# One scan of two elements per state for half 0 of an LSTM cell, and a moved low-weight product

## The chip, the cores and the metric

The kernel runs on one core of a Trainium2 chip. The metric is device time in microseconds. The kernel before takes 479.79 us, the median of 3 runs (479.72 to 480.76).

## What is computed

An LSTM over 256 time steps with batch 8 and 256 hidden units adds its hidden states to x; then a layer with weights modulated by the condition is added:

```python
def step(carry, xw_t):                       # xw = x @ Wx + b
    prev_h, prev_c = carry
    a = xw_t + prev_h @ Wh
    i = sigmoid(a[:, :H]);  f = sigmoid(a[:, H:2*H])
    o = sigmoid(a[:, 2*H:3*H]);  g = tanh(a[:, 3*H:])
    next_c = f * prev_c + i * g
    next_h = o * tanh(next_c)
x = x + lstm(x, cond, Wx, Wh, b)             # h0 = cond, c0 = 0
ys = cond / sqrt(256)
d = rsqrt(einsum('bi,io->bo', ys * ys, W1 * W1) + 1e-8)
x = x + einsum('bsi,io->bso', x * ys[:, None, :], W1) * d[:, None, :]
```

## The kernel before, in words

The hidden units lie on the 128 partitions, in two halves (`h` 0 and 1); the batch of 8 is the free dimension, so the arrays of a step are 128 x 8. Steps `t` = 1 to 255 follow one another strictly, in 16 blocks `n` of 16 positions `s`. The four gates I, G, F, O of a half are PSUM regions that hold a whole block; x @ Wx and the bias of block n+1 are put in while block n runs (`side` on TensorE, lists `X_AT` and `BIAS_AT`).

`h @ Wh` is made of fp16 pieces: h = `H_hi` + `H_lo`, Wh = `wh_hi` + `wh_lo`. Each gate and half takes six products: `hi` (H_hi x wh_hi) and `low_weight` (H_hi x wh_lo) for both rows k, `lo` (H_lo x wh_hi) for k = 0, and `last_product` (H_lo x wh_hi, k = 1), which closes the sum; 48 products in a step. Their order is written out by hand in `recurrence`. It holds waits for `hi_made[0]`, `hi_made[1]`, `lo_made[0]` and `lo_made[1]`, the vector engine's results of the step before; the products between two waits are what TensorE can do meanwhile. Counted from the start of a step: 9 products need only H_hi of half 0, 6 more need H_hi of half 1, then `lo(F)` twice and `low_weight(G)`, `low_weight(I)` of half 0, and behind the wait on `lo_made[1]` the last products of F (both halves), then the rest of G and I of half 0, eleven products of G and I of half 1, and twelve of O.

ScalarE takes per step, in this order: sigmoid of F half 0, sigmoid of F half 1 (line 346), tanh of I and G together for half 0, then half 1 (line 350); then for each half sigmoid of O (line 354) and tanh of the cell (line 358). The sigmoid of i is made of a tanh: the weights of i are halved, and the scan works on a state of twice the cell.

The vector engine takes `kept` (f times the old cell, lines 506 and 509), `cell` (line 522: a `tensor_tensor_scan` of three positions per state, 24 for the 8 states; by multiply and add in sequence it makes (tanh_i + 1) * g + kept), `H_hi` (line 531), the full hidden state (line 536), and `H_lo` (line 549, for half 1 a scan on line 544). Side work of the block stands at the end of a step. `FILL` puts empty engine instructions behind certain steps.

Before the steps the largest weight is found (`widest`, line 454, `row_max`, line 469), turned by TensorE (line 1012), made a power of two, and Wh is split into wh_hi and wh_lo.

## Time and profile before

| | before |
|---|---|
| median of 3 runs | 479.79 us (479.72 to 480.76) |
| the profiled execution, its own time | 479.69 us |
| its span | 477.9 us |
| TensorE matmul, busy | 460.6 us (96%) |
| weight loads, busy | 420.0 us (88%) |
| vector engine | 382.1 us (80%) |
| ScalarE | 270.6 us (57%) |
| granted TensorE clock over the span | 0.999 |

The span is the time from the first to the last instruction of the program; the time of the execution is 1.8 us longer. Busy times count overlapping records once. A matmul record runs from its start to the modelled end of its pass, so several matmuls overlap.

### The profile page before, as it was taken

Reading aid. Unit: us, or ns where it says so; the run is one execution under the profiler, and the core shown is the slowest. Engines: PE = TensorE matmul, PEld = TensorE weight load, DVE = VectorE, ACT = ScalarE, POOL = GpSimd, SP = SyncE. Lnnn points to the kernel's source line nnn. Section 1 sums busy time; section 2 is a strip of 40 time slices with the busy share of each in tenths; the row PEclk is TensorE's granted clock in tenths of the full one; section 3 lists DMA queues with packets and bytes.
Section 4 is the critical chain, followed back from the end, with each engine's and each line's share of the span. In section 5 each row is a group of like instructions: output and inputs, shape, how many; then the busy total and the mean of one; then the engine's idle time right before and its main releaser. Section 6 shows DMA issues by size and latency. Waiting matters only on the chain.

```text
span 477.9 us, 31908 instructions
## 1 busy us (share of the span) xinstructions
PE 460.6 (96%) x13131; PEld 420.0 (88%) x13144; DVE 382.1 (80%) x2796; ACT 270.6 (57%) x2122; POOL 7.3 (2%) x19
## 2 busy tenths in 40 slices
PE   8999999999999999999999999999999999999986
PEld 5988989889898898989889898998989889898885
DVE  6788788887787887788887787887788887787886
ACT  3656565565655656565565655656565565655553
POOL 6000000000000000000000000000000000000000
PEclk9999999999999999999999999999999999999999
DMA  7000010000000001010000001001010000000000
GB/s 232 15 5 5 3 27 5 15 16 4 26 5 26 4 5 27 3 27 4 14 16 4 26 5 27 3 5 27 3 27 4 16 15 4 15 5 16 3 5 25
DMA packets 5954, 8.62 MB, mean 18 GB/s; under 512 B 656, under 2 KB 5040, under 8 KB 5808
## 3 DMA queue, kind: packets, MB, share of 16 engines
q1 hardware_dynamic: 5600, 6.42, 4.6%
q8 instruction: 103, 1.69, 1.4%
q14 instruction: 43, 0.35, 0.2%
q10 hardware_dynamic: 208, 0.15, 0.1%
HBM read 4.48 MB, written 2.10 MB: 14 GB/s over the span
## 4 chain that ended last, share of the span: by engine, by line
PE 89%; DVE 4%; ACT 4%; issue 1%; DMA 1%; SPq 0%; DVEq 0%
PE ig_ps L892 33%; PE fo_ps L892 20%; PE ig_ps L792 10%; PE f_ps L892 7%; PE ig_ps L897 5%; PE fo_ps L792 4%; PE side_ps L810 3%; PE f_ps L792 2%; DVE H_hi L531 2%; ACT scan_in L350 1%; PE f_ps L897 1%; PE fo_ps L897 1%; DMA wh_sb<-in_L_cond_Wh_dram 1%; ACT so L354 1%; PE ig_ps L804 1%
## 5 line engine op out<-in xcount | busy, mean ns | idle before, releaser
L892 PE MATMUL ig_ps<-H_hi,wh_hi 128*128 128x32 f16 x2550 | 243.6, 180 | 0.0
L892 PE MATMUL ig_ps<-H_hi,wh_lo 128*128 128x32 f16 x2550 | 242.8, 180 | 0.0
L892 PE MATMUL fo_ps<-H_hi,wh_hi 128*128 128x32 f16 x1020 | 158.3, 186 | 10.9 <-DVE H_hi L531 7.7
L892 PEld LDWEIGHTS ig_ps<-H_hi,wh_hi 128*128 128x128 f16 x2550 | 166.6, 96 | 0.0
L892 PEld LDWEIGHTS ig_ps<-H_hi,wh_lo 128*128 128x128 f16 x2550 | 155.5, 96 | 0.0
L892 PE MATMUL fo_ps<-H_hi,wh_lo 128*128 128x32 f16 x1020 | 151.7, 180 | 0.0
L892 PE MATMUL ig_ps<-H_lo,wh_hi 128*128 128x32 f16 x1275 | 147.6, 176 | 0.0
L346 ACT ACTIVATE forget<-fo_ps 128x8 f32<-128x8 f32 x255 | 45.3, 178 | 174.1 <-PE fo_ps L897 174.1
L897 PE MATMUL ig_ps<-H_lo,wh_hi 128*128 128x8 f16 x1275 | 140.8, 167 | 0.0
L892 PEld LDWEIGHTS fo_ps<-H_hi,wh_hi 128*128 128x128 f16 x1020 | 84.4, 95 | 47.4 <-DVE H_hi L531 40.9
L350 ACT ACTIVATE scan_in<-ig_ps 128x16 f32<-128x16 f32 x510 | 99.7, 195 | 18.2
L506 DVE TENSOR_TENSOR scan_in<-forget,ig_ps 128x8 f32<-128x8 f32 x240 | 39.8, 166 | 75.2 <-ACT forget L346 74.8
L892 PE MATMUL f_ps<-H_hi,wh_hi 128*128 128x32 f16 x510 | 91.6, 180 | 0.0
L892 PE MATMUL f_ps<-H_hi,wh_lo 128*128 128x32 f16 x510 | 91.6, 180 | 0.0
L892 PE MATMUL fo_ps<-H_lo,wh_hi 128*128 128x32 f16 x510 | 89.8, 176 | 0.0
L892 PEld LDWEIGHTS fo_ps<-H_hi,wh_lo 128*128 128x128 f16 x1020 | 88.5, 98 | 0.1
L897 PEld LDWEIGHTS ig_ps<-H_lo,wh_hi 128*128 128x128 f16 x1275 | 85.9, 96 | 0.0
L892 PEld LDWEIGHTS ig_ps<-H_lo,wh_hi 128*128 128x128 f16 x1275 | 85.7, 96 | 0.0
L897 PE MATMUL fo_ps<-H_lo,wh_hi 128*128 128x8 f16 x510 | 85.3, 167 | 0.0
L792 PE MATMUL ig_ps<-XT,wx_sb 128*128 128x128 f32 x320 | 72.7, 313 | 0.0
L522 DVE TENSOR_TENSOR_SCAN ig_ps<-scan_in 128x24 f32<-128x24 f32 x320 | 69.1, 217 | 0.0
L544 DVE TENSOR_TENSOR_SCAN H_lo<-state_in,H_hi 128x24 f16<-128x24 f32 x255 | 53.0, 208 | 0.0
(150 smaller groups left out, 1185.3 us busy)
## 6 DMA issues: line engine op xcount, KB each, us to landing
out_dram<-o_sb SPq DMA_DIRECT2D x16, 128.0 KB, 2.3
x_in<-in_x_dram SPq DMA_DIRECT2D x15, 128.0 KB, 2.7
wh_sb<-in_L_cond_Wh_dram SPq DMA_DIRECT2D x4, 256.0 KB, 4.2
wx_sb<-in_L_cond_Wx_dram SPq DMA_DIRECT2D x2, 512.0 KB, 7.1
...
bias_rows<-in_L_cond_b_dram ACTq DMA_DIRECT2D x3, 4.0 KB
cond_sb<-in_cond_dram ACTq DMA_DIRECT2D x1, 8.0 KB
```

Of the source, the lines that this page charges most:

```text
L346: nc.scalar.activation(forget[r][:, h], gate_f(q, h)[:, s, :], ACT.Sigmoid, scale=unscale_reg).then_inc(forget_ready[h], 1)
L350: nc.scalar.activation(gates_of(scan_in[r], h), ig_ps[q][h][:, 0:2, s, :], ACT.Tanh, scale=unscale_reg).then_inc(cell1_terms if h == 1 els ...
L354: ins = nc.scalar.activation(so[r][h], o_at(q, h)[:, s, :], ACT.Sigmoid, scale=unscale_reg)
L506: nc.vector.tensor_tensor(slot(scan_in[r][:, 0, 1], 2), forget[r][:, 0], slot(old[0], 2), ALU.mult).then_inc(kept0_ready, 1)
L522: nc.vector.tensor_tensor_scan(cell_at(t, h), scan_in[r][:, h, 0], scan_in[r][:, h, 1], 0.0, ALU.mult, ALU.add).then_inc(c_ready[h], 1)
L531: nc.vector.tensor_tensor(H_hi[h][:, w, w, :], so[r][h], tc[r][h], ALU.mult).then_inc(hi_made[h], 1)
L544: nc.vector.tensor_tensor_scan(H_lo1[:, w, w].rearrange("p s i -> p (s i)"), state_in[t % 2][:], H_hi1[:, w, w].rearrange("p s i -> p (s i ...
L792: return nc.tensor.matmul(to.rearrange("p t s -> p (t s)"), wx_sb[:, k, cols], XT[:, XT_BUFS - 1 if n == 0 and gate == F else n % XT_BUFS, ...
L804: return nc.tensor.matmul(flat[:, cut:], bias_scaled[:], bias_sel[:, row, cut:], start=False, stop=True, skip_group_check=True)
L810: return nc.tensor.matmul(y_ps[:, cols], Z[:, k], w1_sb[:, k, cols], start=(k == 0), stop=(k == KC - 1))
L892: return nc.tensor.matmul(to[:, window, :], w[:, k, cols], part[k][:, s % WIN], start=False, stop=True, skip_group_check=True)
L897: return nc.tensor.matmul(to[:, s, :], wh_hi[:, 1, cols], H_lo[1][:, s % WIN, s % WIN], start=False, stop=True, skip_group_check=True)
```

## The change

- Half 0 of i is a true sigmoid. Its sum moves to the PSUM tensor `f1_ps`, beside f of half 1, and one ScalarE instruction takes the sigmoid of both (16 columns). g of half 0 gets a tanh of its own (8 columns). i of half 0 is no longer halved in Wx, Wh, h0 and the bias.
- The scan of half 0 has two positions per state (16 in all): the first sets i, the second makes g * i + kept. Its state is the cell itself, so its tanh has a scale of 1. Half 1 stays as it was.
- `recurrence`: behind `lo_made[1]` come the last products of F of both halves, then those of I of half 0, and then `low_weight(G)`, `lo(G)` and the last product of G. `low_weight(G, 0, 1)` stood ahead of the wait.
- The x and bias products of i half 0 stand at other positions of the block; the vector engine clears two parts of `f1_ps` instead of one.
- Wh comes in two transfers of 512 KB instead of four of 256 KB, with two reductions of 1024 columns instead of four of 512. The splits of i's weights are one instruction per half. `FILL` changes at steps 0 and 10.

The diff, cut to its core:

```diff
-FILL = {0: 3, 10: 3, 19: 7, 29: 13, 39: 8, 49: 8, 59: 9, 69: 8, 79: 13, 89: 6, 99: 5, 109: 13, 119: 8, 129: 7, 139: 9, 149: 8, 159: 13, 169: 6, 179: 5, 189: 13, 199: 8, 209: 7, 219: 9, 229: 8, 239: 13, 249: 10}
+FILL = {10: 4, 19: 7, 29: 13, 39: 8, 49: 8, 59: 9, 69: 8, 79: 13, 89: 6, 99: 5, 109: 13, 119: 8, 129: 7, 139: 9, 149: 8, 159: 13, 169: 6, 179: 5, 189: 13, 199: 8, 209: 7, 219: 9, 229: 8, 239: 13, 249: 10}
...
-        forget = [sb(f"forget{q}", [P, KC, N]) for q in range(2)]
+        forget0 = [sb(f"forget0{q}", [P, N]) for q in range(2)]
+        half0 = [sb(f"half0{q}", [P, 3, 2 * N]) for q in range(2)]
...
+        def cell_slot(t, h):
+            return cell_at(t, h)[:, 1:2 * N:2] if h == 0 else slot(cell_at(t, h), 2)
+
+        CELL_SCALE = (1.0, 0.5)
...
-                for part in range(2):
-                    cols = slice(part * G4 // 2, (part + 1) * G4 // 2)
-                    sp.dma_start(wh_sb[:, k, cols], Wh[k * P:(k + 1) * P, cols]).then_inc(wh_loaded[k][part], 16)
+                sp.dma_start(wh_sb[:, k, :], Wh[k * P:(k + 1) * P, :]).then_inc(wh_loaded[k], 16)
...
+                act.wait_ge(f0_summed, t)
+                nc.scalar.activation(forget0[r][:], gate_f(q, 0)[:, s, :], ACT.Sigmoid,
+                                     scale=unscale_reg).then_inc(forget0_ready, 1)
+                act.wait_ge(f1_i0_summed, t)
+                nc.scalar.activation(half0[r][:, 0:2, 0:2 * N:2], f1_ps[:, q:4:2, s, :], ACT.Sigmoid,
+                                     scale=unscale_reg).then_inc(f1_i0_ready, 1)
+                act.wait_ge(g0_summed, t)
+                nc.scalar.activation(half0[r][:, 2, 1:2 * N:2], ig_ps[q][0][:, 0, s, :], ACT.Tanh,
+                                     scale=unscale_reg).then_inc(g0_ready, 1)
+                act.wait_ge(ig1_summed, t)
+                nc.scalar.activation(gates_of(scan_in[r], 1), ig_ps[q][1][:, 0:2, s, :], ACT.Tanh,
+                                     scale=unscale_reg).then_inc(cell1_terms, 1)
...
-                    nc.scalar.activation(tc[r][h], slot(cell_at(t, h), 2), ACT.Tanh,
-                                         scale=0.5).then_inc(tc_ready[h], 1)
+                    nc.scalar.activation(tc[r][h], cell_slot(t, h), ACT.Tanh,
+                                         scale=CELL_SCALE[h]).then_inc(tc_ready[h], 1)
...
+                if h == 0:
+                    nc.scalar.activation(half0[0][:, 1, 0:2 * N:2], f1_ps[:, 2, 0, :], ACT.Sigmoid)
+                    nc.scalar.activation(half0[0][:, 2, 1:2 * N:2], ig_ps[0][0][:, 0, 0, :], ACT.Tanh).then_inc(g0_ready, 1)
+                else:
+                    nc.scalar.activation(gates_of(scan_in[0], 1), ig_ps[0][1][:, 0:2, 0, :],
+                                         ACT.Tanh).then_inc(cell1_terms, 1)
...
-                nc.scalar.mul(wx_sb[:, k, 0:HID], wx_sb[:, k, 0:HID], 0.5).then_inc(wx_halved[k], 1)
+                nc.scalar.mul(wx_sb[:, k, P:HID], wx_sb[:, k, P:HID], 0.5).then_inc(wx_halved[k], 1)
...
-            nc.scalar.mul(wh_hi[:, :, 0:HID], wh_sb[:, :, 0:HID], scale_i[:]).then_inc(i_hi_ready, 1)
+            nc.scalar.mul(wh_hi[:, :, 0:P], wh_sb[:, :, 0:P], scale_w[:])
+            nc.scalar.mul(wh_hi[:, :, P:HID], wh_sb[:, :, P:HID], scale_i[:]).then_inc(i_hi_ready, 1)
...
+            for q in range(2):
+                nc.vector.memset(half0[q][:], 0.0).then_inc(scan_set, 1)
...
-            for k, part in ((0, 1), (1, 0), (1, 1)):
-                widest(k, part)
-            dve.wait_ge(chunk_max_ready, 2 * KC)
+            for k in range(KC):
+                dve.wait_ge(wh_loaded[k], 16)
+                nc.vector.tensor_reduce(chunk_max[:, k:k + 1], wh_sb[:, k, :], AX.X, ALU.max,
+                                        apply_absolute_value=True).then_inc(chunk_max_ready, 1)
+            dve.wait_ge(chunk_max_ready, KC)
...
-            split_lo(0, i_cols, scale_i)
+            split_lo(0, i0_cols, scale_w)
+            split_lo(0, i1_cols, scale_i)
...
-                old = [cell_at(t - 1, h) for h in HALVES]
-                dve.wait_ge(forget_ready[0], t)
-                nc.vector.tensor_tensor(slot(scan_in[r][:, 0, 1], 2), forget[r][:, 0], slot(old[0], 2),
+                dve.wait_ge(forget0_ready, t)
+                nc.vector.tensor_tensor(half0[r][:, 1, 1:2 * N:2], forget0[r][:], cell_slot(t - 1, 0),
                                         ALU.mult).then_inc(kept0_ready, 1)
-                dve.wait_ge(forget_ready[1], t)
-                nc.vector.tensor_tensor(slot(scan_in[r][:, 1, 1], 2), forget[r][:, 1], slot(old[1], 2),
+                dve.wait_ge(f1_i0_ready, t)
+                nc.vector.tensor_tensor(slot(scan_in[r][:, 1, 1], 2), half0[r][:, 0, 0:2 * N:2], cell_slot(t - 1, 1),
...
+                    nc.vector.tensor_tensor_scan(cell_at(t, 0)[:, 0:2 * N], half0[r][:, 2], half0[r][:, 1], 0.0,
+                                                 ALU.mult, ALU.add).then_inc(c_ready[0], 1)
...
-                    nc.vector.memset(f1_ps[:, 1 - n % 2, part], 0.0).then_inc(f1_zeroed, 1)
+                    nc.vector.memset(f1_ps[:, 1 - n % 2:4:2, part], 0.0).then_inc(f1_zeroed, 1)
...
-                to = (ig_ps[q][h][:, 1], ig_ps[q][h][:, 0], gate_f(q, h), o_at(q, h))[gate]
+                to = (f1_ps[:, 2 + q] if h == 0 else ig_ps[q][1][:, 1], ig_ps[q][h][:, 0], gate_f(q, h), o_at(q, h))[gate]
...
-                return gate == I or (gate == F and h == 0)
-
-            BIAS_AT = {1: (0, I), 2: (0, G), 3: (1, O), 9: (0, F), 10: (0, O), 11: (1, F), 14: (1, I), 15: (1, G)}
-            X_AT = (((0, I, 0),), ((0, I, 1),), ((0, G, 0),), ((0, G, 1),), ((1, O, 0),), ((1, O, 1),),
+                return (h, gate) in ((0, G), (0, F), (1, I))
...
+            BIAS_AT = {1: ((0, G),), 3: ((1, O),), 9: ((0, F),), 10: ((0, O),), 11: ((0, I), (1, F)), 14: ((1, I),), 15: ((1, G),)}
+            X_AT = (((0, G, 0),), ((0, G, 1),), ((1, O, 0),), ((1, O, 1),), ((0, I, 0),), ((0, I, 1),),
...
-                    if s in (6, 7) or BIAS_AT.get(s) == (1, F):
-                        pe.wait_ge(forget_ready[1], n * BT + s)
-                    if n > 0 and s == 6:
+                    if s in (4, 5, 6, 7, 11):
+                        pe.wait_ge(f1_i0_ready, n * BT + s)
+                    if n > 0 and s == 4:
...
-                for gate in (G, I):
-                    low_weight(gate, 0, 1)
+                low_weight(I, 0, 1)
                 pe.wait_ge(lo_made[1], t)
-                for h in HALVES:
-                    last_product(F, h).then_inc(f_summed[h], 1)
-
-                for gate in (G, I):
-                    lo(gate, 0, 0)
-                last_product(G, 0)
-                last_product(I, 0).then_inc(ig_summed[0], 1)
+                last_product(F, 0).then_inc(f0_summed, 1)
+                last_product(F, 1)
+                lo(I, 0, 0)
+                last_product(I, 0).then_inc(f1_i0_summed, 1)
+                low_weight(G, 0, 1)
+                lo(G, 0, 0)
+                last_product(G, 0).then_inc(g0_summed, 1)
...
-                        pe.wait_ge(forget_ready[0], t)
+                        pe.wait_ge(forget0_ready, t)
                     else:
-                        pe.wait_ge(ig0_ready, t + 1)
+                        pe.wait_ge(g0_ready, t + 1)
```

## Rows read from the trace of the kernel before

**Rows 1.** The page, part 1 (busy time) and part 4 (chain that ended last):
```profile
PE 460.6 (96%) x13131; PEld 420.0 (88%) x13144; DVE 382.1 (80%) x2796; ACT 270.6 (57%) x2122; POOL 7.3 (2%) x19
...
PE 89%; DVE 4%; ACT 4%; issue 1%; DMA 1%; SPq 0%; DVEq 0%
```

**Rows 2.** The waits: who waited for whom, us in total, times, longest:
```profile
PEld fo_ps L892 <- DVE H_hi L531: 40.9, 145, 0.5
```

**Rows 3.** Timeline of TensorE's weight loads: start us, us, engine, line:
```profile
231.23 0.10 PEld L897 LDWEIGHTS fo_ps<-H_lo,wh_hi 128*128 128x128 f16 x1
...
231.61 0.12 PEld L897 LDWEIGHTS ig_ps<-H_lo,wh_hi 128*128 128x128 f16 x2
...
232.55 0.10 PEld L892 LDWEIGHTS fo_ps<-H_hi,wh_hi 128*128 128x128 f16 x1 [0.25 <-DVE H_hi L531]
232.56 0.10 PEld L892 LDWEIGHTS fo_ps<-H_hi,wh_lo 128*128 128x128 f16 x1
...
232.75 0.10 PEld L892 LDWEIGHTS ig_ps<-H_hi,wh_hi 128*128 128x128 f16 x1
232.78 0.10 PEld L892 LDWEIGHTS fo_ps<-H_hi,wh_hi 128*128 128x128 f16 x1
232.80 0.10 PEld L892 LDWEIGHTS fo_ps<-H_hi,wh_lo 128*128 128x128 f16 x1
...
233.03 0.10 PEld L897 LDWEIGHTS fo_ps<-H_lo,wh_hi 128*128 128x128 f16 x1
```

**Rows 4.** Timeline of ScalarE, the same step:
```profile
231.46 0.18 ACT L346 ACTIVATE forget<-fo_ps 128x8 f32<-128x8 f32 x1 [0.73 <-PE fo_ps L897]
231.53 0.17 ACT L346 ACTIVATE forget<-f_ps 128x8 f32<-128x8 f32 x1
...
231.86 0.19 ACT L350 ACTIVATE scan_in<-ig_ps 128x16 f32<-128x16 f32 x1
...
232.12 0.18 ACT L358 ACTIVATE tc<-ig_ps 128x8 f32<-128x8 f32 x1
...
232.34 0.18 ACT L358 ACTIVATE state_in<-ig_ps 128x8 f32<-128x8 f32 x1
233.25 0.18 ACT L346 ACTIVATE forget<-fo_ps 128x8 f32<-128x8 f32 x1 [0.73 <-PE fo_ps L897]
```

**Rows 5.** Timeline of the vector engine, the same step; x2 is cell0 and cell1:
```profile
231.67 0.17 DVE L506 TENSOR_TENSOR scan_in<-forget,ig_ps 128x8 f32<-128x8 f32 x1 [0.23 <-ACT forget L346]
231.75 0.16 DVE L509 TENSOR_TENSOR scan_in<-forget,ig_ps 128x8 f32<-128x8 f32 x1
231.87 0.44 DVE L522 TENSOR_TENSOR_SCAN ig_ps<-scan_in 128x24 f32<-128x24 f32 x2
...
232.09 0.22 DVE L522 TENSOR_TENSOR_SCAN ig_ps<-scan_in 128x24 f32<-128x24 f32 x1
232.33 0.17 DVE L531 TENSOR_TENSOR H_hi<-so,tc 128x8 f16<-128x8 f32 x1
...
232.55 0.18 DVE L531 TENSOR_TENSOR H_hi<-state_in 128x8 f16<-128x8 f32 x1
...
232.76 0.21 DVE L544 TENSOR_TENSOR_SCAN H_lo<-state_in,H_hi 128x24 f16<-128x24 f32 x1
```

**Rows 6.** Timeline of ScalarE, forget0 of steps 8 and 14 (step 121: 231.46):
```profile
28.64 0.18 ACT L346 ACTIVATE forget<-fo_ps 128x8 f32<-128x8 f32 x1 [0.73 <-PE fo_ps L897]
...
39.78 0.18 ACT L346 ACTIVATE forget<-fo_ps 128x8 f32<-128x8 f32 x1 [0.80 <-PE fo_ps L897]
```

**Rows 7.** Timeline of the prologue, vector engine, then TensorE:
```profile
7.78 0.69 DVE L454 TENSOR_REDUCE chunk_max<-wh_sb 128x1 f32<-128x512 f32 x1 [0.94 <-DMA wh_sb<-in_L_cond_Wh_dram]
8.50 0.16 DVE L469 TENSOR_REDUCE row_max<-chunk_max 128x1 f32<-128x4 f32 x1
...
12.88 0.48 DVE L486 SCALAR_TENSOR_TENSOR wh_lo<-wh_sb,scale_i,wh_hi 128x256 f16<-128x256 f32 x1
...
9.07 0.27 PE L1012 MATMUL fo_ps<-ident,row_max 128*1 128x128 f32 x1
```

More of the change, by code:

```diff
@@ L163, in lstm_modulated_residual @@
         wx_loaded = [sem(f"wx_loaded{k}") for k in range(KC)]
-        wh_loaded = [[sem(f"wh_loaded{k}{part}") for part in range(2)] for k in range(KC)]
+        wh_loaded = [sem(f"wh_loaded{k}") for k in range(KC)]
         b_loaded = sem("b_loaded")
@@ L213, in lstm_modulated_residual @@
         pool_prep = sem("pool_prep")
-        f_summed = [sem(f"f_summed{h}") for h in HALVES]
+        f0_summed = sem("f0_summed")
+        f1_i0_summed = sem("f1_i0_summed")
         f1_zeroed = sem("f1_zeroed")
-        ig_summed = [sem(f"ig_summed{h}") for h in HALVES]
+        g0_summed = sem("g0_summed")
+        ig1_summed = sem("ig1_summed")
         o_summed = [sem(f"o_summed{h}") for h in HALVES]
-        forget_ready = [sem(f"forget_ready{h}") for h in HALVES]
+        forget0_ready = sem("forget0_ready")
+        f1_i0_ready = sem("f1_i0_ready")
         kept0_ready = sem("kept0_ready")
-        ig0_ready = sem("ig0_ready")
+        g0_ready = sem("g0_ready")
         cell1_terms = sem("cell1_terms")
@@ L517, in cell @@
                 else:
[L518 removed]
+                    dve.wait_ge(g0_ready, t + 1)
                     if t > 0:
@@ L734, in _ @@
             pool.wait_ge(sel_zero, 1)
-            for g, (rows, factor) in enumerate((((0, KC), 0.5), ((KC, ROWS), 1.0))):
-                for i in range(3):
-                    if i > 0:
-                        pool.wait_ge(sel_ready, 3 * g + i)
-                    part = bias_sel[:, rows[0]:rows[1], :]
-                    nc.gpsimd.affine_select(out=part, in_=part, compare_op=ALU.not_equal, fill=factor,
-                                            base=-QUAD * i - rows[0], pattern=[[-1, rows[1] - rows[0]], [0, P]],
-                                            channel_multiplier=1).then_inc(sel_ready, 1)
+            for i in range(3):
+                if i > 0:
+                    pool.wait_ge(sel_ready, i)
+                nc.gpsimd.affine_select(out=bias_sel[:], in_=bias_sel[:], compare_op=ALU.not_equal, fill=1.0,
+                                        base=-QUAD * i, pattern=[[-1, ROWS], [0, P]],
+                                        channel_multiplier=1).then_inc(sel_ready, 1)
+            for i in range(3):
+                pool.wait_ge(sel_ready, 3 + i)
+                half1_i = bias_sel[:, 1:2, :]
+                nc.gpsimd.affine_select(out=half1_i, in_=half1_i, compare_op=ALU.not_equal, fill=0.5,
+                                        base=-QUAD * i - 1, pattern=[[-1, 1], [0, P]],
+                                        channel_multiplier=1).then_inc(sel_ready, 1)
             count = [0]
@@ L793, in gates_from_x @@
                                         XT[:, XT_BUFS - 1 if n == 0 and gate == F else n % XT_BUFS, k].rearrange("p t s -> p (t s)"),
-                                        start=(k == 0 and (opens_bank(h, gate) if n > 0 else gate == F and h == 1)), stop=True,
+                                        start=(k == 0 and n > 0 and opens_bank(h, gate)), stop=True,
                                         skip_group_check=True)
@@ L821, in keep_warm @@
             def keep_warm(times, t):
-                pe.wait_ge(forget_ready[1], t)
+                pe.wait_ge(f1_i0_ready, t)
                 for _ in range(times):
@@ L998, in _ @@
             pe.wait_ge(h0_ready, 2)
-            for part in range(2):
-                pe.wait_ge(wh_loaded[0][part], 16)
+            pe.wait_ge(wh_loaded[0], 16)
             for h in HALVES:
@@ L1003, in _ @@
                     from_h0(h, gate, 0)
-            for part in range(2):
-                pe.wait_ge(wh_loaded[1][part], 16)
+            pe.wait_ge(wh_loaded[1], 16)
             for gate in (I, G, O):
@@ L1028, in _ @@
                     for k in range(KC):
-                        if h == 0 and gate == I:
+                        if h == 1 and gate == I:
                             pe.wait_ge(wx_halved[k], 1)
```

50 lines of the change are left out of this document (18 added, 32 removed).

## The prediction

> **What bounds the kernel now.** I read the page first, then the waits, then one step of the recurrence on each engine. The page shows TensorE busy for 96% of the span and carrying 89% of the chain that ended last [rows 1]. That would make it a TensorE kernel, but a matmul record here is 0.17 to 0.18 us long while a new product starts every 0.025 us, so "busy" hides waiting. The list of waits shows it: the weight loads of a new step stood idle 40.9 us over 145 steps for the vector engine's `H_hi` [rows 2]. The bound is a cycle through the engines that closes once per step: forget0 starts at 231.46 and again at 233.25 [rows 4], 1.79 us apart, and from step 14 at 39.78 to step 121 at 231.46 the 107 steps take 1.791 us each [rows 4, 6]. 255 such steps are 457 us of the 477.9.
>
> A step has 48 products, and TensorE takes them in program order: one weight load per 0.025 us (from the first F load at 231.23 to the last two of I and G at 231.61 and 231.64: sixteen loads in 0.41 us [rows 3]). Two loops go round it.
>
> Loop A, half 0: last product of F half 0 (load 231.23) [rows 3], forget0 231.46 [rows 4], kept0 231.67, cell0 231.87 to 232.09 [rows 5], tanh 232.12 [rows 4], `H_hi` 232.33 to 232.50 [rows 5], first load of the next step 232.55, then 19 products of 0.025 to the load of the next last F product, 233.03 [rows 3].
>
> Loop B, half 1: the same load 231.23, then sixteen more products to the last of I half 1 at 231.64 [rows 3], tanh of i and g of half 1 from 231.86 to 232.05 [rows 4], cell1 232.09 to 232.31 [rows 5], its tanh 232.34 to 232.52 [rows 4], `H_hi` 232.55 to 232.73, `H_lo` by a scan 232.76 to 232.97 [rows 5], and behind that again the load at 233.03 [rows 3].
>
> Both loops close at 233.03, and the question is how much air each has. Loop B: each hand-over to or on the vector engine and to ScalarE is 0.03 us or so. From the vector engine to a weight load it is 0.05 us where TensorE plainly waited: `H_hi` of half 0 ends at 232.50, load at 232.55; `H_hi` of half 1 ends at 232.73, load at 232.78. `H_lo` of half 1 ends at 232.97 and the load comes at 233.03, 0.06 [rows 3, 5]. So the wait on `lo_made[1]` has at most 0.01 us of air, and loop B is tight. Loop A is tight as well, because the loads up to 233.03 run without a hole.
>
> **The change, part by part.**
>
> The low-weight product of g. It stood before the wait on `lo_made[1]` and now stands behind it, behind the sum of i. Ahead of the wait TensorE has 18 products in the place of 19, so it could be there 0.025 us earlier, but `H_lo` isn't: the load can move from 233.03 by the 0.00 to 0.01 us of air. TensorE stands still for some 0.02 us. Behind the wait there are now 17 products up to the last of I half 1 where there were 16. Loop B gets one product longer: +25 ns. Two things take some of it back. The air is worth 0 to 10 ns, I take 3. And after a real wait the queue of weight loads catches up: behind the load at 232.55 the next comes at 232.56, not 0.025 later, and the hole before 232.78 is paid back at once, 232.75 to 232.80 being two loads [rows 3]; that is worth 0 to 10 ns, I take 5. Net +17 ns for each step, bounds +5 and +25.
>
> Sigmoid of f half 1 with i half 0. These are still four ScalarE instructions ahead of the o gates. forget0 starts 0 to 0.01 us earlier, as above. The new f1-and-i0 sigmoid waits for the third product behind F0, 0.075 us, where ScalarE starts it 0.07 us behind forget0 anyway (231.46, 231.53 [rows 4]); with 16 columns it lasts about 0.20 (tanh of 16 columns: 0.19 [rows 4]) rather than 0.17. kept1 so moves from 231.75 to about 231.77. cell0 behind it starts at 231.87 [rows 5] because of kept0, so this is hidden by 0.02 us, with 0.08 from one small vector instruction to the next. The tanh of g half 0 is ready six products behind F0, at 0.15 us, ends 0.18 later and is 0.33 behind forget0's start, 231.79; cell0 needs it by 231.84. Hidden by 0.05.
>
> Scan of two elements per state. cell0 goes from 24 to 16 positions. A 24-position scan takes 0.22, a product of 8 columns 0.16 to 0.17 [rows 5]: at most 0.05 for 16 positions, so a gain between 0 and 0.025 us, on loop A alone. cell1 keeps 24. Loop A thus gets 0.025 (one product fewer) and 0 to 0.025 shorter, and none of it counts: cell1 doesn't wait for cell0 but for the tanh of half 1, which ends at 232.05 [rows 4], 0.04 before cell1's start at 232.09 [rows 5], and the start of the next step's last products waits for half 1's `H_lo`. What is late next after the stall at the end of loop A is loop B, longer than before.
>
> Side work. The x and bias products of i half 0 move from positions 0 and 1 to 4, 5 and 11, as many in sum; the clearing of the bank covers 64 columns instead of 32 at four positions per block. TensorE's idle time of 0.25 us before 232.55 [rows 3] covers both the waits on `f1_i0_ready`, long satisfied there, and an uneven split. The extra clearing lies between cell1 and `H_hi` of half 0, on loop A, which has its new 0.025 to 0.05 us. I cost both at nothing; if the cover failed, a few tens of ns at 4 of 16 positions, under 1 us.
>
> Six steps from 28.64 to 39.78 last 1.86 us each [rows 6] because the vector engine has the root's steps to do; loop B doesn't set them, so they don't grow. 255 - 6 - 1 (the first is led in by the prologue) leaves 248 steps: 248 x 17 ns = +4.2 us; bounds 1.2 and 6.2.
>
> Prologue. Wh comes in two transfers and its maximum in two reductions of 1024 columns. The last reduction of 512 starts at 7.78 and takes 0.69, and the reduction over it is at 8.50; TensorE takes `row_max` at 9.07 [rows 7], behind its own products from Wh, with 0.4 us to spare (8.50 + 0.16 against 9.07). If the data lands at the same time, 1024 columns take between 0.69 and twice that; near the upper end, as long rows pay mostly by the column, so say 1.2 to 1.4. The row is then 0.5 to 0.7 later and 0.1 to 0.3 remain after the spare. The split of i0 and i1 adds a vector instruction twice ahead of the first steps, each 0.1 or so: the one of 256 columns starts at 12.88 and takes 0.48 [rows 7]. Against that stand two issues of transfers less. I take +0.4, bounds -0.3 and +0.9. The tail is unchanged.
>
> Sum, against the profiled execution (479.69: span 477.89 and 1.80 around it, 0.10 below the median of 479.79): 479.7 + 4.2 + 0.4 = 484.3.
>
> **The rivals.**
>
> Full price, no catching up: 248 x 25 ns = 6.2, with a prologue up to +0.9: 486.3 to 486.8. It decides if the air at 233.03 is none and the load queue doesn't catch up. It is the upper part of my own case.
>
> The wait doesn't bind: if TensorE could take `H_lo` of half 1 within 0.03 us instead of 0.05, the sum of F half 0 would close one product earlier and the last of I half 1 stand where it was. The order up to `hi_made[1]` is unchanged, and that wait holds TensorE too (the hole before 232.78 [rows 3]), so the step would stay at 1.79: 480.1. Against it: no load follows a vector result in less than 0.05 in these rows. It decides once the hand-over is under 0.035.
>
> Faster: cell1 is started by the end of cell0, not by ScalarE. cell0 ends at 232.09 and cell1 starts at 232.09 [rows 5]. If that is the cause, a shorter cell0 starts cell1, its tanh and `H_lo` earlier. It needs the tanh of half 1 to be usable with no hand-over at all, 0.032 earlier than assumed; then the step changes by 17 - 32 = -15 ns, 479.7 - 3.7 = 476.0. Against it: in the same rows kept1 starts at 231.75 while kept0 runs to 231.84, so the vector engine starts an instruction before the one in front has ended; and 0.03 separates ScalarE's result from the vector engine everywhere (231.64 to 231.67 [rows 4, 5]). The Trainium skill, page "VectorE: DVE Perf Modes", section "The DRAIN you can't avoid", states that the next instruction does not start until the pipe of the one before is empty. By that rule cell1 would be bound to cell0's end and this rival the result; kept0 and kept1, 0.08 apart with 0.17 each, speak against it here.
>
> More than one product: a disturbance that the lists of before don't price, such as the vector engine's stream shifting against its filler instructions (the list FILL changes) or ScalarE's new sigmoid holding up kept1 and cell0 beyond their 0.02 us. A second 0.025 us in each step gives 484.3 + 6.2 = 490.5.
>
> **How the numbers follow.** Loop B longer by one product, full price included: 0.81, likeliest 484.3. The wait doesn't bind: 0.08 (480.1, a time within 0.2%). Faster by cell0's end: 0.06. More than one product: 0.05. A measurement of this kernel tells about 0.2%, 1.0 us, from no change. So slower 0.86, same 0.08, faster 0.06. The main case alone spans 481.5 (248 steps of +8 ns, prologue -0.3) to 487.5 (full price, 0.9 and some spread); with the two rivals below left out this holds 0.8.
>
> **What would show it.** Right: in the profile after, forget0 starts 1.81 us apart; the loads of a step have a hole of 0.02 us before the last F product, 0.05 behind the end of `H_lo`; cell1 starts 0.03 to 0.04 behind the tanh of half 1 and clearly after cell0's end; 107 steps from step 14 to step 121 take 193.3 to 193.6 us in place of 191.7. Wrong: steps of 1.79 with no such hole (the wait didn't bind), or cell1 starting at cell0's end with a shorter cell0 and steps under 1.79. A step over 1.83 us, or single steps lengthened by tenths, would mean another cause.

## The result, and the profile after

The changed kernel takes 485.16 us, the median of 5 runs (483.96 to 485.54), against 479.72 us before, the median of 5 runs (479.30 to 480.76). The ratio is 1.0108, 95% interval 1.0093 to 1.0122: slower by 1.1%.

The profiled execution took 483.96 us with a span of 482.2, 4.3 us more than before. It is the fastest of the five: its mean granted clock was 1.000, that of the other four 0.989 to 0.996, with spans of 482.5 to 483.6. The trace so explains 4.3 us of the difference; the 1.2 us between its time and the median lie in executions that have no trace.

| | before | after |
|---|---|---|
| span of the profiled execution | 477.89 us | 482.15 us |
| first forget0 | 16.05 | 17.02 |
| forget0 of step 14 | 39.78 | 40.64 |
| forget0 of step 121 | 231.46 | 233.86 |
| a step, from these two over 107 | 1.791 | 1.806 |
| forget0 of step 255, the last | 471.55 | 475.82 |
| from there to the end | 6.34 | 6.33 |

So 0.97 us lie ahead of the first forget0, 3.3 us in the 254 steps between the first and the last, nothing in the tail.

ScalarE in the profile after: forget0 of step 14, and the whole of step 121 (start us, us, engine, line, out and in; compare [rows 4, 6]):

```profile
40.64 0.18 ACT L352 ACTIVATE forget<-fo_ps 128x8 f32<-128x8 f32 x1 [0.76 <-PE fo_ps L918]
...
233.86 0.18 ACT L352 ACTIVATE forget<-fo_ps 128x8 f32<-128x8 f32 x1 [0.72 <-PE fo_ps L918]
233.94 0.18 ACT L355 ACTIVATE half<-f_ps 128x16 f32<-128x16 f32 x1
234.02 0.17 ACT L358 ACTIVATE half<-ig_ps 128x8 f32<-128x8 f32 x1
234.29 0.19 ACT L361 ACTIVATE scan_in<-ig_ps 128x16 f32<-128x16 f32 x1
...
235.67 0.18 ACT L352 ACTIVATE forget<-fo_ps 128x8 f32<-128x8 f32 x1 [0.73 <-PE fo_ps L918]
```

Before, the tanh of half 1 started 0.40 us behind forget0; it now starts 0.43 behind. The vector engine in the same step (L519 and L522 are kept0 and kept1, L536 is cell0 with 16 positions, L539 cell1, L548 H_hi, L561 H_lo of half 1; compare [rows 5]):

```profile
234.07 0.16 DVE L519 TENSOR_TENSOR half<-forget,ig_ps 128x8 f32<-128x8 f32 x1 [0.22 <-ACT forget L352]
234.16 0.17 DVE L522 TENSOR_TENSOR scan_in<-half,ig_ps 128x8 f32<-128x8 f32 x1
234.27 0.20 DVE L536 TENSOR_TENSOR_SCAN ig_ps<-half 128x16 f32<-128x16 f32 x1
234.52 0.22 DVE L539 TENSOR_TENSOR_SCAN ig_ps<-scan_in 128x24 f32<-128x24 f32 x1
234.72 0.17 DVE L548 TENSOR_TENSOR H_hi<-so,tc 128x8 f16<-128x8 f32 x1
...
234.98 0.17 DVE L548 TENSOR_TENSOR H_hi<-state_in 128x8 f16<-128x8 f32 x1
...
235.19 0.21 DVE L561 TENSOR_TENSOR_SCAN H_lo<-state_in,H_hi 128x24 f16<-128x24 f32 x1
```

cell0 ends at 234.47 and cell1 waits another 0.05 us, until 0.04 behind the end of the tanh of half 1 (234.29 + 0.19). H_hi of half 0 comes 0.01 to 0.02 us earlier behind forget0 than it did (0.86 where it was 0.87), and nobody makes use of it. The weight loads of the next step show where it ends (compare [rows 3]):

```profile
235.13 0.10 PEld L913 LDWEIGHTS ig_ps<-H_hi,wh_hi 128*128 128x128 f16 x1
235.21 0.10 PEld L913 LDWEIGHTS fo_ps<-H_hi,wh_hi 128*128 128x128 f16 x1
235.22 0.10 PEld L913 LDWEIGHTS fo_ps<-H_hi,wh_lo 128*128 128x128 f16 x1
...
235.40 0.10 PEld L913 LDWEIGHTS f_ps<-H_hi,wh_lo 128*128 128x128 f16 x1
235.45 0.10 PEld L918 LDWEIGHTS fo_ps<-H_lo,wh_hi 128*128 128x128 f16 x1
235.47 0.10 PEld L918 LDWEIGHTS f_ps<-H_lo,wh_hi 128*128 128x128 f16 x1
```

There are two holes, gaps between two loads of more than the usual 0.025 us. At the wait on `H_hi` of half 1 TensorE stands for 0.05 us more than that (235.13 to 235.21), and at the wait on `H_lo` of half 1 for 0.02 more (235.40 to 235.45). `H_lo` ends at 235.40, the load follows 0.05 behind.

In the prologue a different wait took over. TensorE, then the vector engine (L790 turns x of block 0, L1030 turns `row_max`, L479 is the two reductions of Wh; compare [rows 7]):

```profile
7.00 0.39 PE L998 MATMUL fo_ps<-h0T,wh_sb 128*128 128x128 f32 x2
9.48 0.44 PE L790 MATMUL side_ps<-ident,x_in 128*128 128x128 f32 x2 [2.09 <-DMA x_in<-in_x_dram]
...
9.98 0.27 PE L1030 MATMUL fo_ps<-ident,row_max 128*1 128x128 f32 x1
```

```profile
5.04 2.34 DVE L479 TENSOR_REDUCE chunk_max<-wh_sb 128x1 f32<-128x1024 f32 x2
7.41 0.15 DVE L482 TENSOR_REDUCE row_max<-chunk_max 128x1 f32<-128x2 f32 x1
```

`row_max` is ready at 7.56, 1.1 us earlier than before, and waits for TensorE, which waits 2.09 us for the transfer of x.

### The profile page after: what moved, and what is told of

It is laid out like the page before. It is cut to its first block, busy times and chain, and to the rows that moved or that the text cites. A ratio compares the mean times of both kernels' runs of the same rounds, so it can differ in the third digit from the quotient of the medians.

```text
span 482.2 us, 31906 instructions
## 1 busy us (share of the span) xinstructions
PE 466.4 (97%) x13131; PEld 426.1 (88%) x13144; DVE 378.9 (79%) x2798; ACT 269.8 (56%) x2124; POOL 7.7 (2%) x19
## 4 chain that ended last, share of the span: by engine, by line
PE 90%; DVE 4%; ACT 2%; DMA 1%; issue 1%; ACTq 0%; DVEq 0%
PE ig_ps L913 27%; PE fo_ps L913 20%; PE f_ps L913 14%; PE ig_ps L813 7%; PE f_ps L813 4%; PE ig_ps L918 4%; PE fo_ps L813 4%; PE side_ps L831 3%; PE f_ps L918 2%; PE fo_ps L918 2%; ACT scan_in L361 2%; DVE fo_ps L539 2%; DMA x_in<-in_x_dram 1%; DVE H_hi L548 1%; PE ig_ps L825 1%
## 5 line engine op out<-in xcount | busy, mean ns | idle before, releaser
L913 PE MATMUL ig_ps<-H_hi,wh_lo 128*128 128x32 f16 x2040 | 208.7, 180 | 0.0
L913 PE MATMUL f_ps<-H_hi,wh_lo 128*128 128x32 f16 x1020 | 146.6, 180 | 0.0
L913 PEld LDWEIGHTS ig_ps<-H_hi,wh_lo 128*128 128x128 f16 x2040 | 142.6, 96 | 0.0
L918 PE MATMUL ig_ps<-H_lo,wh_hi 128*128 128x8 f16 x1020 | 134.5, 167 | 0.0
L913 PE MATMUL f_ps<-H_hi,wh_hi 128*128 128x32 f16 x1020 | 129.8, 180 | 0.0
L913 PEld LDWEIGHTS f_ps<-H_hi,wh_lo 128*128 128x128 f16 x1020 | 97.6, 96 | 0.0
L519 DVE TENSOR_TENSOR half<-forget,ig_ps 128x8 f32<-128x8 f32 x240 | 39.4, 164 | 72.8 <-ACT forget L352 72.5
L918 PE MATMUL fo_ps<-H_lo,wh_hi 128*128 128x8 f16 x510 | 88.6, 174 | 0.0
L913 PEld LDWEIGHTS f_ps<-H_hi,wh_hi 128*128 128x128 f16 x1020 | 87.3, 96 | 0.0
L918 PEld LDWEIGHTS ig_ps<-H_lo,wh_hi 128*128 128x128 f16 x1020 | 79.5, 96 | 0.0
L913 PEld LDWEIGHTS ig_ps<-H_lo,wh_hi 128*128 128x128 f16 x1020 | 79.5, 96 | 0.0
L913 PE MATMUL f_ps<-H_lo,wh_hi 128*128 128x32 f16 x510 | 74.6, 176 | 0.0
L361 ACT ACTIVATE scan_in<-ig_ps 128x16 f32<-128x16 f32 x255 | 48.8, 191 | 24.6
```

The source lines that it names most:

```text
L361: nc.scalar.activation(gates_of(scan_in[r], 1), ig_ps[q][1][:, 0:2, s, :], ACT.Tanh, scale=unscale_reg).then_inc(cell1_terms, 1)
L519: nc.vector.tensor_tensor(half0[r][:, 1, 1:2 * N:2], forget0[r][:], cell_slot(t - 1, 0), ALU.mult).then_inc(kept0_ready, 1)
L913: return nc.tensor.matmul(to[:, window, :], w[:, k, cols], part[k][:, s % WIN], start=False, stop=True, skip_group_check=True)
L918: return nc.tensor.matmul(to[:, s, :], wh_hi[:, 1, cols], H_lo[1][:, s % WIN, s % WIN], start=False, stop=True, skip_group_check=True)
```

## The experiments

The theory: two loops set the step, the one over half 1 is longer by a product since the change, the one over half 0 is shorter and doesn't count, and the prologue's part is a matter of transfers. The rivals: the new scan and sigmoids cost the time; cell1 is started by the end of cell0; the cost is a single loss at the wait, whatever stands behind it; the prologue pays for the split of i's weights. "Step" is always taken between forget0 of step 14 and of step 121, from one profile of each kernel; medians are compared with runs of the kernel before on the same chip. Between chips the step of one and the same kernel differed by 2 and 4 ns (shown further down), so differences of that size between two profiles say nothing.

### The move undone

```diff
                 low_weight(I, 0, 1)
+                low_weight(G, 0, 1)
                 pe.wait_ge(lo_made[1], t)
...
-                low_weight(G, 0, 1)
                 lo(G, 0, 0)
```

> The changed kernel with the low-weight product of g half 0 put back ahead of the wait for H_lo of half 1; all else stays changed. Theory (half 1's loop is one product longer): 16 products behind the wait again, so the step falls from 1.806 us to the 1.789 to 1.792 of before, 248 steps by 14 to 17 ns are 3.5 to 4.2 us: 480.5 to 481.5 us by the median of the changed kernel (485.2), 479.8 to 480.5 by its profiled run (483.96); no hole in the weight loads before the last F product. Rival 1 (the prologue or the new ScalarE instructions cost the time): step stays at 1.80 to 1.81. Rival 2 (cell1 starts at cell0's end): cell0's scan of 16 positions, 0.20 us in place of 0.22, starts cell1 0.017 earlier and the step falls to 1.77 to 1.775.

Measured: 480.62 us, ratio 1.0034 (1.0020 to 1.0047); step 1.789, first forget0 17.21. No hole is left before the last F product (L918), but one stands at the wait on `H_hi` of half 1 (233.49 to 233.53; on average 0.02 us over a load's 0.025). That `H_hi` ends at 233.47:

```profile
233.30 0.17 DVE L548 TENSOR_TENSOR H_hi<-state_in 128x8 f16<-128x8 f32 x1
```

```profile
233.49 0.10 PEld L913 LDWEIGHTS ig_ps<-H_hi,wh_hi 128*128 128x128 f16 x1
233.53 0.10 PEld L913 LDWEIGHTS fo_ps<-H_hi,wh_hi 128*128 128x128 f16 x1
...
233.75 0.10 PEld L913 LDWEIGHTS ig_ps<-H_hi,wh_lo 128*128 128x128 f16 x1
233.78 0.10 PEld L918 LDWEIGHTS fo_ps<-H_lo,wh_hi 128*128 128x128 f16 x1
```

The step is back, 0.003 below that of before. The place of one product thus holds the whole cost of the steps, 17 ns from this kernel to the changed one; sigmoid, shorter scan and the rest cost nothing that can be seen. The 3 ns are not shown to be their gain: this profile is from another set of runs than that of the kernel before, and instructions that did not change are shorter in it too (`H_hi` of half 1: 174.6 ns on average, 175.4 before). The 0.3% that are left are of the size of the prologue's 1 us.

What sets the step here is neither of the two loops. TensorE waits for `H_hi` of half 1, and from there ten loads run without a hole to the last F product. This third path, `H_hi` of half 1 and the products behind it, comes back below.

### The move alone

```diff
-                for gate in (G, I):
-                    low_weight(gate, 0, 1)
+                low_weight(I, 0, 1)
                 pe.wait_ge(lo_made[1], t)
...
+                low_weight(G, 0, 1)
                 for gate in (G, I):
                     lo(gate, 0, 0)
```

> The kernel before with that one product alone moved behind the wait. Theory: step 1.806 to 1.809 us, prologue as before, so 479.7 + 248 x 0.014 to 0.017 = 483.2 to 483.9 us; a hole of 0.02 us in the weight loads ahead of the last F product, cell1 starting 0.03 behind the tanh of half 1 and after cell0's end. Rival (the scan and the sigmoids make the changed kernel slower): step stays at 1.792, 479.7 us.

Measured: 483.32 us, ratio 1.0092 (1.0070 to 1.0115); step 1.807. In the kernel before, the move alone costs 15.6 ns per step, about as much as all of the change (14.4). The hole stands ahead of the last F product (L897), as forecast:

```profile
234.34 0.10 PEld L892 LDWEIGHTS ig_ps<-H_hi,wh_lo 128*128 128x128 f16 x1
234.39 0.10 PEld L897 LDWEIGHTS fo_ps<-H_lo,wh_hi 128*128 128x128 f16 x1
234.40 0.10 PEld L897 LDWEIGHTS f_ps<-H_lo,wh_hi 128*128 128x128 f16 x1
```

### Two products behind the wait

```diff
-                for gate in (G, I):
-                    low_weight(gate, 0, 1)
                 pe.wait_ge(lo_made[1], t)
...
+                for gate in (G, I):
+                    low_weight(gate, 0, 1)
                 for gate in (G, I):
                     lo(gate, 0, 0)
```

> The kernel before with both low-weight products of half 0, of g and of i, moved behind the wait on H_lo of half 1: a second step of the dose. Theory: one product moved cost 15 ns per step (1.792 to 1.807, the rest of its 25 taken back by air and by the load queue catching up); the second one has nothing left to take back and costs its full 25: step 1.831 to 1.833 us, a hole of 0.045 in the weight loads ahead of the last F product, 483.3 + 248 x 0.025 = 489.4 to 489.7 us. Rival (the first move's cost was a one-time loss at the wait, whatever stands behind it): step stays at 1.807, 483.3 us.

Measured: 490.85 us, ratio 1.0224 (1.0205 to 1.0244); step 1.833. The median is 1.2 us above the expected range (489.4 to 489.7); the step is the expected one, and the first forget0 was late in this profile (17.77 where the same prologue had 16.05), so the miss lies at least in part outside the steps. The first product cost 15.6 ns, the second 26: a dose, with a first part that is partly taken back. What is taken back shows in the rows: before, the load stood 0.06 behind `H_lo` and the loads ran at 0.025 each; once TensorE really waits, it stands 0.05 behind, the second load follows after 0.015 and the third after 0.03.

```profile
239.37 0.10 PEld L892 LDWEIGHTS f_ps<-H_lo,wh_hi 128*128 128x128 f16 x1
239.45 0.10 PEld L897 LDWEIGHTS fo_ps<-H_lo,wh_hi 128*128 128x128 f16 x1
239.46 0.10 PEld L897 LDWEIGHTS f_ps<-H_lo,wh_hi 128*128 128x128 f16 x1
239.49 0.12 PEld L892 LDWEIGHTS ig_ps<-H_hi,wh_lo 128*128 128x128 f16 x2
```

### A product of half 1 into the hole, in the changed kernel

```diff
                 hi(G, 1, 0)
+                hi(I, 1, 0)
...
-                hi(I, 1, 0)
                 for gate in (G, I):
                     low_weight(gate, 1, 0)
```

> The changed kernel with the product of H_hi and wh_hi for i of half 1, row 0, moved from behind the wait on H_lo of half 1 to ahead of the wait on H_hi of half 1, where the changed kernel's weight loads have a hole of 0.047 us. Theory of two loops: half 1's loop gets 0.025 us shorter, half 0's loop 0.025 longer, and that one has 0.05 to spare now: step 1.781 us, 25 ns off 248 steps, 6.2 us: 477.8 (profiled) to 479.0 us, faster than the kernel before. Rival (another wait binds, such as the one on H_hi of half 1): step stays between 1.79 and 1.806. If the move only shifts work (TensorE bound by its own products), no change at all: 1.806.

Measured: 477.68 us, ratio 0.9965 (0.9954 to 0.9975); step 1.780. It is 25 ns off each step against the changed kernel, and faster than the kernel before. The hole before the products that need `H_hi` of half 1 is filled, a small one before the last F product stays (0.015 over a load's 0.025 on average):

```profile
232.34 0.12 PEld L913 LDWEIGHTS ig_ps<-H_hi,wh_hi 128*128 128x128 f16 x2
232.39 0.10 PEld L913 LDWEIGHTS fo_ps<-H_hi,wh_hi 128*128 128x128 f16 x1
...
232.59 0.10 PEld L913 LDWEIGHTS f_ps<-H_hi,wh_lo 128*128 128x128 f16 x1
232.62 0.10 PEld L918 LDWEIGHTS fo_ps<-H_lo,wh_hi 128*128 128x128 f16 x1
```

Two loops alone don't explain that it beats `low_back` by 8 ns per step on the same chip (1.780 against 1.789), as both have the same 16 products behind the wait on `lo_made[1]`. What differs is the third path: from the wait on `H_hi` of half 1 to the last F product there are ten products in `low_back` and in the kernel before, nine here and in the changed kernel. With ten, this path closes last; with nine, the wait on `H_lo` does. The theory had left it out.

### The same move in the kernel before

The diff is the same, in the kernel before.

> The kernel before with the move that gained 25 ns per step in the changed kernel: H_hi x wh_hi of i half 1 ahead of the wait on H_hi of half 1. Theory of two loops: in the kernel before half 0's loop has no air (19 products from its start to the last F product, loads without a hole), so it grows by one product although half 1's shrinks: step 1.815 to 1.817 us, 479.4 + 248 x 0.024 = 485.2 to 485.7 us. It would show that the shorter loop of half 0 (two-position scan, F0 closed one product earlier) is what the changed kernel brings and doesn't use. Rival (the move is worth 0.01 to 0.025 us by itself in any kernel): step 1.767 to 1.782, below 477.5 us.

Measured: 485.31 us, ratio 1.0112 (1.0093 to 1.0131); step 1.813, 22 ns longer. The same edit gains 25 ns in one kernel and loses 22 in the other. In the kernel before, half 0's loop has next to no air (3 of the product's 25 ns are hidden) and grows by the rest; in the changed one it has become shorter. So the two-position scan and the earlier sum of F do shorten something, and the changed kernel leaves it lying in its holes. How much each of the two brings wasn't separated.

This run also closes the rival of cell1 and cell0. Half 1's tanh comes early here. ScalarE's row first, then the vector engine's, cell0 and cell1 of the same step:

```profile
234.51 0.19 ACT L350 ACTIVATE scan_in<-ig_ps 128x16 f32<-128x16 f32 x1
```

```profile
234.55 0.22 DVE L522 TENSOR_TENSOR_SCAN ig_ps<-scan_in 128x24 f32<-128x24 f32 x1
...
234.74 0.22 DVE L522 TENSOR_TENSOR_SCAN ig_ps<-scan_in 128x24 f32<-128x24 f32 x1
```

cell1 starts at 234.74 while cell0 runs to 234.77, and 0.04 behind the end of the tanh (234.70). In all fourteen profiles cell1 starts 32 ns behind the end of that tanh (averages over steps 16 to 250: 31.6 to 32.4), while its distance from cell0's end goes from -25 ns here to +50 in `two_behind`. So the equality of the two times in the kernel before [rows 5] was chance.

The Trainium skill says on the page "VectorE: DVE Perf Modes", section "The DRAIN you can't avoid", that the next instruction waits for the pipe of the one before to empty, but the same paragraph adds that one which is not held starts earlier. The prediction used the first half alone. The trace agrees with the second: cell1 starts inside cell0's record.

### Wh in four transfers again

```diff
-                sp.dma_start(wh_sb[:, k, :], Wh[k * P:(k + 1) * P, :]).then_inc(wh_loaded[k], 16)
+                for part in range(2):
+                    cols = slice(part * G4 // 2, (part + 1) * G4 // 2)
+                    sp.dma_start(wh_sb[:, k, cols], Wh[k * P:(k + 1) * P, cols]).then_inc(wh_loaded[k][part], 16)
```

The reductions and the waits go with it.

> The changed kernel with Wh in four transfers and four reductions as before; the recurrence stays changed. In the changed kernel's trace the first forget0 is at 17.02 us instead of 16.05, TensorE stands still 2.09 us for x_in, and the maximum of Wh is ready 1.1 us earlier than before. Theory (Wh in two parts lets the transfers of Wx start 1 us earlier and x_in lands behind them): x_in is there by 8.6 us, first forget0 at 16.1 to 16.3, steps stay at 1.806, 1.0 us off: 483.0 (profiled), and the runs scatter less. Rival (the split of i's weights into halves costs the prologue): first forget0 stays near 17.0.

Measured: 482.96 us, ratio 1.0078 (1.0056 to 1.0100); first forget0 16.01, step 1.806. The prologue's 1.0 us is the transfer split alone; the split of i's weights is in this kernel too and costs nothing that can be seen. Such a difference is clear of the scatter of most profiles, not of all: with Wh in two parts and all other transfers as in the changed kernel the first forget0 is at 16.88 to 17.21 (four profiles), with Wh in four at 15.59 to 16.05 (five), and once at 17.77 (`two_behind`), where the last part of Wh landed at 9.04 instead of 7.3 to 7.8. TensorE turns x at 8.53 and doesn't wait for it:

```profile
8.53 0.38 PE L797 MATMUL side_ps<-ident,x_in 128*128 128x128 f32 x2
```

### x for block 0 issued first

```diff
             act.dma_start(cond_sb[:], cond).then_inc(cond_loaded, 16)
+            act.dma_start(x_in[:, 0, :], x_rows[0:BT]).then_inc(x_loaded[0], 16)
             act.wait_ge(bias_cleared, 1)
...
-            act.dma_start(x_in[:, 0, :], x_rows[0:BT]).then_inc(x_loaded[0], 16)
```

> The changed kernel with the transfer of x for block 0 issued ahead of the three bias transfers on ScalarE's queue, so about 1 us earlier; Wh stays in two parts. Theory (x_in is what the changed kernel's prologue waits for: TensorE idle 2.09 us until 9.48, while the maximum of Wh is ready at 7.56): x_in lands by 7.5 to 8.0, TensorE's next bound is the second transfer of Wx at about 9.9, first forget0 at 15.2 to 15.6 in place of 17.02, the steps stay at 1.806: 1.4 to 1.8 us off the profiled 483.96, 482.2 to 482.6. Rival (the splits of i's weights or the reductions set the prologue): first forget0 stays at 16.5 to 17.0. If the bias, now later, binds: first forget0 above 16.

Measured: 483.34 us, ratio 1.0075 (1.0056 to 1.0094), the profiled run 482.46; first forget0 15.50, step 1.806. The step and the profiled run are as expected; the median is 0.7 us above the expected range, as runs of this kernel at a granted clock of 1.000 reach 483.84. With Wh in two parts and x issued ahead of the bias, 1 us earlier, the prologue is 1.5 us shorter than in the changed kernel and no longer than before (15.59 to 16.05). The late x was the cause, not the size of the parts of Wh as such.

### Versions that put the two together

`best_x` is the product in the hole with x issued first; `best_wh4` has Wh in four parts instead; `best_xsp` puts x onto SyncE's queue between Wh and Wx:

```diff
+            load_x(0)
             for k in range(KC):
                 sp.dma_start(wx_sb[:, k, :], Wx[k * P:(k + 1) * P, :]).then_inc(wx_loaded[k], 16)
```

> Both together: the i product of half 1 ahead of the wait on H_hi of half 1 and x for block 0 issued first. Theory: the savings add up, as one lies in the steps (1.780 us each) and one ahead of them (first forget0 15.2 to 15.6): 477.7 - 1.4 to 1.8 = 475.9 to 476.3 us, 0.6 to 0.7% under the kernel before. Rival (a clock that comes later, since TensorE has fewer idle stretches to show): no more than 0.5 us off 477.7.

Measured: 477.85 us (476.94 to 480.01), ratio 0.9963 (0.9948 to 0.9977). A miss by 1.5 us. The first forget0 was at 15.95, since the bias, now issued behind x, came late, and the step was 1.783. The clock, the rival, is not the cause: it was 1.000 in the profiled run. TensorE's row with the wait:

```profile
12.19 0.17 PE L823 MATMUL ig_ps<-bias_sel,bias_parts 96*128 96x8 bf16 x1 [0.69 <-ACT bias_scaled L416]
```

> The kernel with the i product of half 1 ahead of the wait on H_hi of half 1 (steps of 1.780 us, 477.7 us measured), and Wh in four transfers and reductions as before. Theory: wh_four took the first forget0 from 17.02 to 16.01 us and left the steps alone, so the two add up: 477.7 - 1.0 = 476.7 us, ratio to before 0.994. Rival (the prologue's saving is eaten by a later wait when the steps are shorter, as with x first, where the gain didn't show in the median): 477.5 or more.

Measured: 477.65 us, ratio 0.9950 (0.9938 to 0.9962); first forget0 15.91, step 1.784. The time is 1 us above the expected one and inside the rival's.

> As best_x, with Wh in two transfers, but x for block 0 goes onto SyncE's queue between Wh and Wx, and the bias transfers keep their place on ScalarE's queue. In best_x the bias came late: GpSimd started on it at 8.38 us instead of 7.33 and TensorE stood 0.69 us for bias_scaled, first forget0 15.95. Theory (only the order of transfers matters): x_in lands by 7.5, the bias is on time, first forget0 at 15.2 to 15.5, steps 1.780: 476.0 to 476.3 us. Rival (the transfers share one rate, and x ahead of Wx delays Wx, which then binds): first forget0 at 15.9 or later, 476.7 us or more.

Measured: 477.35 us, ratio 0.9945 (0.9933 to 0.9958); first forget0 15.71, step 1.784. The time is again the rival's, while the first forget0 lies between theory and rival.

All three missed by 1 to 1.5 us, and all three at least in part in the step, which had been 1.780 with the product in the hole alone, on another chip. The last set of runs put that kernel beside `best_xsp` on one chip.

> The same kernel as hi_ahead, beside best_xsp on one chip. Its steps were 1.780 us with the first forget0 at 17.00; the three kernels with a shorter prologue had 15.7 to 15.95 and steps of 1.783, which gave the prologue's gain back. Theory (3 ns per step are the difference between two sets of runs, not of the kernels): here its steps are 1.783 too, time 478.4 to 478.7, about 1.0 to 1.3 above best_xsp. Rival (the shorter prologue makes longer steps): steps 1.780 and 477.7 here.

> The same kernel as best_xsp, beside hi_ahead on one chip. Theory: first forget0 at 15.5 to 15.9 and steps equal to those of hi_ahead in the same set, so 1.0 to 1.3 us faster than it: 476.4 if steps are 1.780, 477.3 if 1.783. Rival: its steps are 3 ns longer than those of hi_ahead in the same set and both take the same time.

Measured: the product alone 477.67 us (477.39 to 480.60), ratio 0.9980 (0.9965 to 0.9994), step 1.782, first forget0 16.88; with x on SyncE's queue 476.04 us (475.94 to 476.95), ratio 0.9943 (0.9931 to 0.9956), step 1.779, first forget0 15.67. The product alone missed its expected 478.4 to 478.7 and took the rival's time; but the rival itself, that a shorter prologue lengthens the step, falls, as the step with the shorter prologue is even 3 ns shorter here. On one chip the two savings add up: 1.6 us between the medians, a little over the expected 1.0 to 1.3; of the 1.8 us between the profiled spans 1.2 lie ahead of the first forget0. The step of one and the same kernel differed by 2 and 4 ns between sets (1.780 and 1.782, 1.784 and 1.779), 0.4 to 1.1 us in sum. In `best_xsp` the difference lies with ScalarE and the vector engine, whose instructions were all a little shorter the second time (cell1 217 and 216 ns; from forget0 to the end of `H_lo` of half 1 1.508 and 1.503 us on average); why is open. The best version, `best_xsp`, is 0.55% faster than the kernel before in both sets.

## Why the prediction was right, and where it was off

The direction, the size and the mechanism in the steps held: 485.16 against 484.3, inside 481.5 to 487.5. Part of the closeness is luck: of the profiled run's 4.3 us the steps have 3.3 where 4.2 were forecast, and the prologue has 1.0 where 0.4 was, by a mechanism that the prediction had wrong. By the predicted steps:

**The low-weight product of g** was priced at +17 ns in a step. The step grew by 14.4 ns in the changed kernel, by 15.6 where the move was made alone, and by 17 from `low_back`. Over the 254 steps that is 3.3 us in the place of 4.2. The averages over steps 16 to 250 of the two traces take the 14.4 apart: the product costs 25 ns from forget0 to the tanh of half 1; 6 are taken back behind the wait (5 forecast), where the time from the load of the last F product to forget0 falls from 227 to 221 ns; 2 were air (3 forecast); and some 3 ns, put at nothing, are gone from the instructions between, 1.6 of them from the tanh of half 1 (193 ns before, 191 after). Those 3 ns are within the scatter between profiles. The full price, 25 ns, appears where the second product is moved (26).

**The two loops** were one path short. In the kernel before, the last F load comes 56 ns behind the end of `H_lo` where 53 to 54 are the least, and what holds it is the path from `H_hi` of half 1 over ten products, with its hole before 232.78 [rows 3]; the loop through `H_lo` would have let it go 2 to 3 ns earlier. The move leaves the third path as it is, one product fewer ahead of the last F product and one more behind, so the sum did not suffer. The gain of `hi_ahead` over the kernel before can't be told without it.

**Sigmoid and tanh** were costed at nothing, with kept1 moving 0.02 us: it starts 0.30 behind forget0, where it was 0.29. That held, and `low_back` shows it: everything new but the move gives 1.789.

**The scan** was to gain 0 to 0.025 us on a loop that doesn't count. It lasts 200 ns instead of 217. That is 2.1 ns for a position. The Trainium skill, page "DVE: opcode table, instruction layouts, handler registers and perf-mode slots", section "6. Datapath and trigger behaviour", says that the built-in scan runs at half throughput; with the 0.96 GHz that the Trainium skill's page "VectorE: DVE Perf Modes", section "Specifications", gives for the engine that is an estimate of 16.7 ns for eight positions, and the trace agrees with its 17.

**Side work and clearing** were costed at nothing; the steps take 1.804 to 1.807 us at every position of a block (medians), so that held.

**The six steps of the root** were to stay as they are. They became shorter: from the first forget0 to that of step 14 the 13 steps took 23.73 us before and 23.62 after, though the other seven grew. The six themselves ([rows 6], step 8 to 14) went from 11.14 us to 10.98; the move alone has them at 11.04. It is a small term with the sign not foreseen, and which instruction brings it is open.

**The prologue** is the step that failed. I said that the longer reduction would make `row_max` 0.5 to 0.7 us late, and took +0.4 us. The reductions took 1.21 us each, as forecast, but `row_max` came 1.1 us early, since the last of Wh landed at 5.94 instead of 7.75; x landed late instead. Wx is issued 1 us sooner (two issues fewer stand ahead of it) and its data flows while x is still on its way: x for block 0 took 7.0 us from issue to landing, where it had been 5.5. The cost was +0.97 us, just above the bound of +0.9. I looked at the change's own transfers and not at who is behind them. `wh_four` and `x_first` each take the 1 us away, by two ways.

**What was to be seen.** Step, hole, the 0.05 behind `H_lo` and the start of cell1 are as announced; the 107 steps take 193.2 us, a hair under the announced 193.3 to 193.6. The larger hole, at the wait on `H_hi` of half 1, was not announced.

**The rivals.** That the wait doesn't bind is excluded by the hole in front of it and by the dose. That cell1 follows cell0's end is excluded by `before_hi_ahead`. The full price without catching up and more than one product per step did not occur: 14.4 ns are less than one product.

The 1.2 us between the profiled run and the median of the changed kernel were in no term of the sum; the last section says what can be told of them.

## What to carry to other kernels

In a recurrence where several chains close at nearly the same time, list them all, also those that share most of their way (here the one that branches off at `H_hi` of half 1), and count for each wait what stands ahead of it and what stands behind it: a product moved across costs its whole slot on the chain behind, and is free only on the chain that had the slack. A change that shortens one of two balanced loops brings nothing until work is moved from the other loop into the hole that it leaves; look for the hole, here 0.05 us in the weight loads, and fill it. When a transfer is merged or made earlier, look at the landing of every other transfer of that time.

## What had not been expected

- After a real wait the stream of weight loads takes back part of what it lost, which was foreseen, but not all of what the second load gains. Steady loads are 0.025 us apart; behind a wait the second follows after 0.015, the third after 0.030, and then 0.025 again, so 5 ns remain. The first product moved across a wait cost 16 ns, the second 26.
- The granted clock fell for 3.4 us within two of the fourteen profiled runs, although TensorE was busy for all of that time. In `before_hi_ahead` this stretch lies between 36.4 and 39.8 us, behind steps in which the vector engine does the root's work and TensorE was 91% busy. Busy time by stretch (stretch, us, then each engine, granted clock, DMA share, GB/s):

```profile
30.00:36.00 6.00, 5.46 (x173) 4.86 (x170) 4.81 (x40) 3.08 (x26) 0.00 (x0) 1.00 0.01 4
36.40:39.70 3.30, 3.30 (x73) 3.16 (x70) 2.68 (x23) 1.52 (x13) 0.00 (x0) 0.50 0.02 5
40.00:46.00 6.00, 5.88 (x179) 5.24 (x176) 4.49 (x36) 4.13 (x32) 0.00 (x0) 1.00 0.01 3
```

  The clock is 0.50 there, the lower level of 1.2 GHz. The two steps in that stretch took 2.13 us each, some 0.26 more than the root's steps ahead of them (1.88 to 1.85): 0.5 us in all. In `low_behind`, where it lies between 441.3 and 444.7 behind steps with TensorE 100% busy, the steps in it lost 0.13 us together. Of the ten runs of `low_back` five had a mean clock of 0.998 to 1.000 and 479.9 to 480.2 us, five 0.995 to 0.996 and 481.1 to 481.5. Such stretches are so a possible part of the 1.2 us between the changed kernel's profiled run and its median, but the two traced ones cost less than that, `best_x` scattered by 2.5 us at 0.999 and 1.000 too, and no trace shows a slower run of the changed kernel: this stays open.
- GpSimd's last cast of the bias took 0.28 us in the changed kernel, 0.50 in `x_first` and 0.90 in `best_x`, where it came 1 us later, beside long instructions of the vector engine. In both it ended 0.15 us behind the one it ran beside (in `best_x` at 11.61 and 11.46), which suggests that it was held up by it; no run tests that. With the same order of transfers this goes far to explain the 0.45 us by which the first forget0 of `best_x` is behind that of `x_first`:

```profile
10.71 0.90 POOL L781 CAST bias_parts<-bias_rest 32x128 bf16<-32x128 f32 x1
```

```profile
10.40 1.06 DVE L499 SCALAR_TENSOR_TENSOR wh_lo<-wh_sb,scale_w,wh_hi 128x768 f16<-128x768 f32 x1
```
